# First attention of a six-stage kernel: stacked query parts, keys copied by DMA, values by four heads, division on GpSimd

**Trace summary.** One profiled execution on the slowest core, in us unless ns is written; L12 is line 12 of the kernel. 1 busy time (PEld: TensorE's weight loads), 2 busy tenths in 40 slices (PEclk: granted clock), 3 DMA queues, 4 the chain that ended last, 5 costly groups with the idle time before them and its releaser, 6 DMA issues. The chain is left out here.

```text
span 4630.2 us, 88434 instructions
## 1 busy us (share of the span) xinstructions
PE 3767.1 (81%) x28219; PEld 3357.2 (73%) x28219; DVE 2888.2 (62%) x6907; ACT 2367.9 (51%) x6290; POOL 702.9 (15%) x847
## 2 busy tenths in 40 slices
PE   0499999999999996999999980799566119999989
PEld 0388888888888885777777760798344119899989
DVE  8577767777777775666666660566444774466656
ACT  0377777777777773555555540565222003344433
POOL 0000000000000000111111117222555006000034
PEclk9999999999999997999999995899677559999999
DMA  3700000000000000000000002555110001243333
GB/s 85 215 1 0 0 0 0 0 0 0 0 0 0 0 0 13 0 0 0 0 0 0 0 0 75 164 194 159 30 29 26 0 24 54 65 121 116 116 94 93
DMA packets 124688, 194.05 MB, mean 42 GB/s; under 512 B 20067, under 2 KB 93316, under 8 KB 123602
## 3 DMA queue, kind: packets, MB, share of 16 engines
q1 hardware_dynamic: 87570, 101.15, 7.2%
q0 software_dynamic: 35168, 91.62, 6.9%
q10 hardware_dynamic: 1888, 0.54, 0.1%
HBM read 124.04 MB, written 65.80 MB: 41 GB/s over the span
## 5 line engine op out<-in xcount | busy, mean ns | idle before, releaser
L473 ACT ACTIVATE attn_prob<-ring,attn_neg_max 96x288 f32<-96x288 f32 x777 | 377.8, 491 | 358.2 <-DVE attn_neg_max L517 357.1
L663 ACT ACTIVATE lat_prob<-lring,lat_neg_max 96x96 f32<-96x96 f32 (+2 forms) x795 | 276.0, 413 | 377.8 <-DVE lat_neg_max L696 377.8
L482 ACT ACTIVATE attn_prob<-attn_prob,attn_inv_sum 96x288 f32<-96x288 f32 x774 | 355.8, 528 | 0.2 <-DVE attn_inv_sum L524 0.2
L696 DVE TENSOR_REDUCE lat_neg_max<-lring 96x1 f32<-96x96 f32 (+2 forms) x795 | 234.8, 346 | 170.8 <-PE lring L619 166.7
L124 PE MATMUL ring<-k_t,q_t 128*96 128x288 f32 x777 | 264.2, 340 | 85.4 <-DVE k_t L1092 66.3
L517 DVE TENSOR_REDUCE attn_neg_max<-ring 96x1 f32<-96x288 f32 x777 | 305.6, 443 | 10.0 <-PE ring L126 7.7
L636 PE MATMUL lat_p_o<-lat_prob_t,lv 96*32 96x288 f32 (+2 forms) x1578 | 305.8, 330 | 0.0
L119 DVE TENSOR_TENSOR attn_prob_t<-attn_p_t,attn_prob_t 96x864 fp32r<-96x864 f32 x258 | 270.5, 1049 | 34.6 <-ACT attn_prob_t L115 32.8
L618 PE MATMUL lring<-lk_t,lq_t 128*96 128x96 f32 (+2 forms) x1590 | 265.1, 291 | 3.2 <-ACT t_t L1329 2.5
L1896 ACT ACTIVATE ex_act<-ex_p_g 128x384 f32<-128x384 f32 (+1 forms) x256 | 123.4, 482 | 273.0 <-PE ex_p_u L126 189.5
L124 PE MATMUL attn_p_o<-attn_prob_t,v 96*128 96x288 f32 x771 | 248.8, 323 | 0.0
(11 more groups left out here) (426 smaller groups left out, 12572.0 us busy)
## 6 DMA issues: line engine op xcount, KB each, us to landing
ex_raw<-in_L_ffn_ew POOLq DMA_DIRECT2D x48, 512.0 KB, 4.3
xs<-zero_rows SPq DMA_DIRECT2D x20, 640.0 KB, 8.7
ex_x<-xs SPq DMA_DIRECT2D x32, 384.0 KB, 5.8
ys<-ex_y SPq DMA_DIRECT2D x32, 384.0 KB, 2.6
ex_x<-xs SPq DMA_DIRECT2D x32, 360.0 KB, 5.1
ys<-ex_y SPq DMA_DIRECT2D x32, 360.0 KB, 4.6
sh_x<-rows SPq DMA_DIRECT2D x32, 288.0 KB, 3.7
h<-h SPq DMA_DIRECT2D x4, 1152.0 KB, 12.7
```

Source lines behind the costliest of these rows:

```text
L473: act.activation(self.prob[:, hd % 2, j, 0:n], self.ring[u % len(self.ring)][0:TR, 0:n], ACT.Exp, bias=self.neg_max[:, hd % 2, j:j + 1], a ...
L482: act.activation(p, p, ACT.Copy, scale=self.inv_sum[:, hd % 2, j:j + 1]).then_inc(self.scaled.sem, 1)
L663: act.activation(self.prob[:, hd % 2, self.row[j]:self.row[j] + TR * (j + 1)], self.place(hd, j), ACT.Exp, bias=self.neg_max[:, hd % 2, j: ...
L696: dve.tensor_reduce(self.neg_max[:, hd % 2, j:j + 1], self.place(hd, j), AX.X, ALU.max, negate=True).then_inc(self.max_done.sem, 1)
```

**Starting point.**

| what | value |
|---|---|
| time before, median of 3 (lowest to highest) | 4638.53 us (4634.12 to 4641.95) |
| profiled execution, its span | 4631.74 us, 4630.2 us |
| busy share of the span: PE, DVE, ACT, POOL | 81%, 62%, 51%, 15% |
| busy from 500 to 1000 us, all of it first attention: PE, DVE, ACT, POOL | 474.27, 354.26, 382.30, 5.17 us |
| granted TensorE clock in that stretch | 0.99 of full |
| zeroing of the expert slots in DRAM (SyncE's queue, after the loading of h) | 20 transfers of 640.0 KB |
| highest DMA rate in a fortieth of the span (the second, in which the stage begins) | 215 GB/s |

**Task.**

```python
q = _split_heads(x @ Wq + bq, 16)
k = _split_heads(x @ Wk + bk, 16)
v = _split_heads(x @ Wv + bv, 16)
pattern = jnp.einsum('bhid,bhjd->bhij', k, q) * scale
prob = jax.nn.softmax(pattern, axis=-2)
out = jnp.einsum('bhis,bhid->bhsd', prob, v)
return concat(out) @ Wo + bo        # added to h; x is the layer norm of h
```

**Change tried.** The low part of a head's queries now stands in the 64 rows that were zero, under or over the high part, so that one tile of 128 rows holds both; a score tile takes two matmuls, against keys (high, then low) that stand twice, once in each half. GpSimd makes these copies with four DMAs for each pair of heads, and the projection of a pair is moved one step ahead for it. Values are projected for four heads at a time, and the output projection adds up two pairs in PSUM before VectorE adds it to `h`. GpSimd does the division of the probabilities that ScalarE did. The zeroing of the expert slots moves from SyncE's queue to ScalarE's, ahead of the stage's loop.

```diff
-    def pe_scores(self, pe, b, hd, claim, q, k, mask=None):
+    def scores(self, hd, j):
+
+        return self.ring[(self.use(hd) + j) % len(self.ring)][0:TR, 0:S]
+
+    def pe_scores(self, pe, b, hd, claim, q, k):
         for j in range(NJ):
-            u = self.use(hd) + j
-            claim(pe, b, u)
-            n = self.keys(j)
-            bank = self.ring[u % len(self.ring)]
-            mm = product(pe, bank[0:TR, 0:n], q(hd, j), k(hd, n), True, mask is None)
-            if mask is not None:
-                mm = pe.matmul(bank[0:TR, TR * j:n], mask[0], mask[1], start=False, stop=True)
+            claim(pe, b, self.use(hd) + j)
+            for part in range(2):
+                mm = pe.matmul(self.scores(hd, j), q(hd, j), k(hd, part), start=part == 0, stop=part == 1)
             mm.then_inc(self.scored.sem, 1)
...
+    def pool_scale(self, pool, b, hd):
+        wait(pool, self.inv_done, b, hd + 1)
+        pool.sem_inc(self.inv_seen, 1)
+        for j in range(NJ):
+            p = self.prob[:, hd % 2, j]
+            pool.tensor_scalar(p, p, self.inv_sum[:, hd % 2, j:j + 1], None, ALU.mult).then_inc(self.scaled.sem, 1)
+
+    def pool_steps(self, pool, b, late=None):
+        def step(hd):
+            self.pool_scale(pool, b, hd + 1)
             if hd in (late or {}):
-                late[hd](act, b)
+                late[hd](pool, b)
 
         self.steps(b, step)
...
-    q_t = sb("q_t", [128, 2, 2, 2, S], F32R)
-    k_t = sb("k_t", [128, 2, 2, S], F32R)
-    v = sb("v", [TR, 2, 2, NJ, 3, HD], F32R)
-    o_t = sb("o_t", [128, 2, S], F32)
+    q_t = sb("q_t", [128, 2, 2, S], F32R)
+    k_of_pair = sb("k_of_pair", [128, 2, 2, S], F32R)
+    k_t = sb("k_t", [128, 2, 2, 2, S], F32R)
+    v = sb("v", [TR, 2, 2, NJ, 4, 2, HD], F32R)
+    o_t = sb("o_t", [128, 4, S], F32)
...
-    qk_at = {hd: hd // 2 + 1 for hd in steps if hd % 2 == 0}
-    v_at = {hd: hd // 2 + 1 for hd in steps if hd % 2}
-    X_AT = NH - 3
-    out_at = {hd: hd // 2 - 1 for hd in steps if hd % 2}
+    qk_at = {hd: (hd + 3) // 2 for hd in steps if hd % 2}
+    v_at = {hd: (hd + 2) // 4 for hd in steps if hd % 4 == 2}
+    X_AT = NH - 4
+    out_at = {hd: (hd - 5) // 4 for hd in steps if hd % 4 == 1}
 
     order = []
     for hd in steps:
         order += [("s", hd + 1, j) for j in range(NJ)]
         order += [("q", qk_at[hd]), ("k", qk_at[hd])] if hd in qk_at else []
-        order += [("v", v_at[hd])] if hd in v_at else []
+        order += [("v", v_at[hd], i) for i in range(2)] if hd in v_at else []
         order += [("x", k) for k in range(KD)] if hd == X_AT else []
         order += [("o", out_at[hd], i) for i in range(2)] if hd in out_at else []
 
...
-            sp.wait_ge(zero_done, 1)
-            xs = keep["xs"].rearrange("(n p) d -> n p d", p=128)
-            for i in range(0, xs.shape[0], 5):
-                sp.dma_start(xs[i:i + 5].rearrange("n p d -> p n d"), zero[:, :, :].to_broadcast([128, 5, D])).then_inc(xs_zeroed, 16)
-            sp.wait_ge(xs_zeroed, 16 * (xs.shape[0] // 5))
...
+            def stack_keys(m):
+                def stack(pool, b):
+                    wait(pool, k_low, b, m + 1)
+                    pool.sem_inc(k_seen, 1)
+                    for i in range(2):
+                        for half in range(2):
+                            pool.dma_start(k_t[HD * half:HD * half + HD, m % 2, i], k_of_pair[HD * i:HD * i + HD, m % 2])\
+                                .then_inc(k_stacked[m % 2].sem, 16)
+                return stack
+
+            late = {hd: stack_keys(m) for hd, m in qk_at.items()}
+            stack_keys(KE)(pool, -1)
+            heads.pool_scale(pool, -1, NH)
+            stack_keys(KE + 1)(pool, -1)
+            heads.pool_steps(pool, -1, late)
+            late[6] = lambda pool, b: norm.pool_inverse(pool, eps, minus_half, at_turn(b))
             with pool.Fori(0, B) as b:
-                norm.pool_inverse(pool, eps, minus_half, at_turn(b))
+                heads.pool_steps(pool, b, late)
+            for i in range(2):
+                pool.wait_ge(k_stacked[i].sem, 64 * (KE // 2 * B + 2 - i))
 
...
+            act.wait_ge(zero_done, 1)
+            xs = keep["xs"].rearrange("(n p) d -> n p d", p=128)
+            for i in range(0, xs.shape[0], 5):
+                act.dma_start(xs[i:i + 5].rearrange("n p d -> p n d"), zero[:, :, :].to_broadcast([128, 5, D])).then_inc(xs_zeroed, 16)
+            act.wait_ge(v_zeroed, 4)
...
-            def project_v(m):
+            def project_v(g):
                 def values(pe, b):
-                    u = at_use("v", m)
-                    ring.claim(pe, b, u)
-                    cols = slice(128 * (m % KE), 128 * (m % KE) + 128)
-                    for j in range(NJ):
-                        for k in range(KD):
-                            mm = matmul3(pe, ring.bank(u)[0:TR, 128 * j:128 * j + 128], parts(x_t, k, slice(TR * j, TR * j + TR)),
-                                         parts(wv, k, cols), k == 0, k == KD - 1)
-                    mm.then_inc(v_full.sem, 1)
+                    cols = slice(4 * HD * (g % KV), 4 * HD * (g % KV) + 4 * HD)
+                    for i, tiles in enumerate(halves):
+                        u = at_use("v", g, i)
+                        ring.claim(pe, b, u)
+                        for n, j in enumerate(range(NJ)[tiles]):
...
             def q(b):
                 def parts(hd, j):
+                    m = hd // 2
                     if j == 0 and hd % 2 == 0:
-                        wait(pe, q_low, b, hd // 2 + 1)
-                        wait(pe, k_low, b, hd // 2 + 1)
-                    return tuple(q_t[:, hd // 2 % 2, hd % 2, p, TR * j:TR * j + TR] for p in range(2))
+                        wait(pe, q_low, b, m + 1)
+                        wait(pe, k_stacked[m % 2], b, 64 * (m // 2 + 1))
+                    return q_t[:, m % 2, hd % 2, TR * j:TR * j + TR]
                 return parts
...
             def values(b):
                 def parts(hd, kt):
-                    if hd % 2 == 0 and kt == 0:
-                        wait(pe, v_low, b, hd // 2 + 1)
-                    return tuple(v[:, hd // 2 % 2, p, kt, hd % 2:hd % 2 + 2] for p in range(2))
+                    g = hd // 4
+                    if hd % 4 == 0 and kt == 0:
+                        wait(pe, v_low, b, 2 * g + 2)
+                    first = HD * (2 * (hd % 4) - hd % 2)
+                    return tuple(v_flat[:, g % 2, p, kt, first:first + 2 * HD] for p in range(2))
                 return parts
...
-            def output(m):
+            def output(g):
 
                 def part_of_result(pe, b):
-                    wait(pe, heads.heads_out, b, m + 1)
+                    wait(pe, heads.heads_out, b, 2 * g + 2)
                     for i, tiles in enumerate(halves):
-                        u = at_use("o", m, i)
+                        u = at_use("o", g, i)
                         ring.claim(pe, b, u)
                         for n, j in enumerate(range(NJ)[tiles]):
                             to = ring.bank(u)[0:TR, D * n:D * n + D]
-                            mm = pe.matmul(to, o_t[:, m % 2, TR * j:TR * j + TR], wo[:, m % KE], start=True, stop=m != KE - 1)
+                            for m in range(2 * g, 2 * g + 2):
+                                mm = pe.matmul(to, o_t[:, m % 4, TR * j:TR * j + TR], wo[:, m], start=m % 2 == 0, stop=m % 2 == 1 and m != KE - 1)
                             if m == KE - 1:
                                 mm = pe.matmul(to, ones[:, :], bo[:, :], start=False, stop=True)
                         mm.then_inc(out_done.sem, 1)
                 return part_of_result
...
-            keys = lambda hd, n: tuple(k_t[:, hd // 2 % 2, p, 0:n] for p in range(2))
+            v_flat = v[:, :, :, :, :, :, :].rearrange("p a c j h e d -> p a c j (h e d)")
+            keys = lambda hd, part: k_t[:, hd // 2 % 2, hd % 2, part]
...
                         r = slice(HD * i, HD * i + HD)
-                        ins = biased_low(q_t[r, m % 2, i, 1], ring.bank(at_use("q", m))[r, 0:S], bq[r, m % KE:m % KE + 1], q_t[r, m % 2, i, 0])
+                        other = slice(HD * (1 - i), HD * (1 - i) + HD)
+                        ins = biased_low(q_t[other, m % 2, i], ring.bank(at_use("q", m))[r, 0:S], bq[r, m % KE:m % KE + 1], q_t[r, m % 2, i])
                     ins.then_inc(q_low.sem, 1)
                     wait(dve, k_high, b, m + 1)
-                    biased_low(k_t[:, m % 2, 1], ring.bank(at_use("k", m))[:, 0:S], bk[:, m % KE:m % KE + 1], k_t[:, m % 2, 0])\
+                    biased_low(k_of_pair[:, m % 2, 1], ring.bank(at_use("k", m))[:, 0:S], bk[:, m % KE:m % KE + 1], k_of_pair[:, m % 2, 0])\
                         .then_inc(k_low.sem, 1)
```

More of the change, by code:

```diff
@@ L383, in __init__ @@
         self.inv_sum = sb(name + "_inv_sum", [TR, 2, NJ], F32)
-        self.p_t_all = pb(f"{name}_p_t", [TR, NJ, BANK], F32)
-        self.p_t = [self.p_t_all[:, kt] for kt in range(NJ)]
```

(125 more changed lines are left out.)

56 lines of the change are left out of this document (20 added, 36 removed).

**Predicted.** TensorE was taken to set the attention loop's pace; 1.6 us saved less 0.3 us charged per pair, over 128 pairs, gave about 165 us, less 10 us at the start: about 155 us saved. Predicted 4475 us, between 4400 and 4560.

**After the run.** The kernel now needs 2.7% more time.

The changed kernel took 4764.58 us, median of 4 runs (4760.44 to 4767.55), beside 4640.24 us for the kernel before on the same chip: a ratio of 1.027, 95% interval 1.0252 to 1.0287. It is 124 us slower, where 155 us less were forecast.

The account below looks back on a forecast made before the run.

Parts of the forecast that it names:

- The matmul time removed: Attention loop, TensorE: 6 of 18 score matmuls go, 0.8 us per pair; fewer, wider value matmuls save at least 0.4 us.
- the charge for uneven steps: Attention loop: every fourth step, under 3 us of matmuls, is too short to hide softmax or copies; 0.3 us per pair.
- earlier waiting: Attention loop: TensorE waits 0.64 us per pair, mostly for the keys' low part; earlier projection returns about 0.4 us.
- what it costs GpSimd to issue a copy: Attention loop: 0.54 us per DMA issue; with six divisions and four issues GpSimd needs 4.9 to 6.4 us per pair.
- The forecast's sum: Whole launch: about 155 us saved net, giving 4480 us; the stated prediction is 4475 us.
- the strongest danger: Attention loop: GpSimd's division over 1.5 us a tile makes GpSimd set the pace, about 4700 us; chance of slower 0.07.
- The start: Stage's start: zeroing 12.8 MB competes with loading h and takes 60 us, of which 10 us are charged.
- the 215 of the forecast: Stage's start: assumed rate of 215 GB/s for zeroing 12.8 MB, which then takes 60 us.
- the forecast gain: Whole launch: about 155 us saved net, from about 165 us in the loop less 10 us at the start.

**Why the prediction was wrong.**

**The main cause.** The change's order of steps puts a step with no matmuls beside scores, transposes and values right behind a projection of queries and keys, so that TensorE arrives before the copied keys have landed. In a usual case the scores could start 4.8 us after the first of the four copies was issued, and TensorE had 2.3 us of work for that time. It waits for the keys 82 us in 1000 us of the loop, and 22 of the 41 waits are followed by a stretch at half clock. With the order alone changed (projections a step earlier, one piece of other matmuls in every step), and everything else of the change kept, the kernel took 4616.1 us instead of 4764.6, no wait for the key copies was left and the granted clock of the loop rose from 0.95 to 0.99. That edit gives the copies more time and fills the empty steps at once; the share of each was not separated. With the order of the change but without the copies it took 4660.8 us. So late keys cost about 104 us. About half of that is clock: with twelve useless matmuls issued into the wait the kernel took 4712.8 us, 52 us less, at a clock of 0.98.

**The matmul time removed was right.** The forecast took 1.2 us per pair of heads off TensorE. With the fewer matmuls, and without key copies and GpSimd's division, TensorE was busy 861 of 1000 us in 83 pairs, 10.4 us each, where before it was busy 947 us in 82.7 pairs, 11.5 us: 1.1 us less, at a clock of 0.99 in both.

**The step that failed is the charge for uneven steps.** The forecast gave 0.4 us per pair of earlier waiting back and charged 0.3 us for steps too short to hide the softmax and the copies, so that TensorE would have idled 0.1 us less per pair. Its idle time per pair was 0.64 us before. It rose by 1.3 us, to 1.98 us (155 us in 78.5 pairs), in the changed kernel, and to 1.67 us (139 in 83) even without copies and GpSimd's division. There it ate nearly the whole 1.1 us: that kernel took 4653 us, no better than before, and its loop was only 14 us shorter.

Two terms stand behind this. The forecast worked out what it costs GpSimd to issue a copy, 0.54 us, but gave no time to its landing, a median of 2.9 us from issue. And it put the loss by the clock at nothing: in the changed kernel TensorE was busy 845 us in 78.5 pairs, 10.8 us each instead of the 10.4 at a clock of 0.99, so half clock took back some 0.4 of the 1.1 us. Together, 0.7 us less work and 1.3 us more idle time make about 0.65 us more per pair, where 1.3 us less were forecast. (The forecast's sum comes to about 4480 us and its last line says 4475; nothing hangs on the difference.) The forecast treated TensorE's own work as the length of a step; the waits show that with less of it in a step, the latencies beside it (the exponential of the step's first scores, the high and low parts of the probabilities, the copies of the keys) set the length.

**Where the idle time went, when one wait was removed.** Without copies, the key projection waited 111 us in 1000 us of the loop (105 with the division back on ScalarE too) for a PSUM bank that the exponential of the same step's first score tile frees. A likely reason is that six score matmuls instead of nine bring TensorE to that bank earlier. With a fifth bank, in the kernel without copies and with the division on ScalarE, this wait vanished and the transposes waited 73 us for the probabilities' copies instead (which, split in two for this, also took some 0.3 us longer per head); the time fell by 40 us, from 4653.5 to 4613.9, where the vanished wait came to over 160 us in the whole loop. There the waits stood behind one another, and taking one away lengthened the next.

**The division on GpSimd was named as the strongest danger, and was a small one.** The forecast put a tile at 0.45 to 0.7 us and feared over 1.5; it took 1.00 us. The page "GPSIMD Engine Reference" of the Trainium skill, section "Engine selection", calls one-input elementwise work on GpSimd roughly line-rate, in a row that compares it with VectorE; here 96x288 took 1000 ns on GpSimd, where a 128x288 operation of the same kind took 504 ns on VectorE and the same division 528 ns on ScalarE, so this trace does not agree. Still, with the division back on ScalarE the kernel only fell to 4736.3 us, and the wait for keys only from 82 to 67 us per 1000. GpSimd was busy for 636 of 1000 us, and it did not set the pace. The kernel became slower, but not in the way that was named.

**The start was mis-sized.** 10 us were charged for the zeroing, as competition with the loading of h; the stage starts 29 us later. What was overlooked is that ScalarE itself is held: issuing the 20 DMAs occupied its queue for 39.4 us, while the first part of x waited there. With the zeroing back on SyncE's queue the kernel took 4745.0 us, 20 us less. Why the issuing takes that long was not tested; the DMA engines moved about 385 GB/s for most of it, and not the 215 of the forecast, so they may have held it.

**What stays open.** In the longest wait for the keys GpSimd's queue stood idle for 2.74 us before the copies; this came three times in 1000 us of the changed kernel, and no row says why. The better order of steps took 4616 us, but 4744 us with a fifth PSUM bank: its waits gathered in one place and its clock was 0.90. No run separates the clock's part of the 128 us; an estimate from the busy times (885 us in 78.5 pairs against 895 us in 85.5) is 0.8 us per pair, about 100 us. That the forecast gain can be had from this change was not shown. The best complete variant gained 16 us on the kernel before; its loop gained 58 us, and it still has the late start. That order with the zeroing on SyncE's queue was not run.

**What to carry to other kernels.**

When matmuls are taken out of a software pipeline that TensorE sets the pace of, lay out each step with the time that is left, and look for the step that is shortest behind the one that produces its operands: the saving is worth only what the shortest step can give. Spread the other work so that every step has some, before moving data by a longer way. Count a copy until it has landed, and not only its issue. And count the waits by length as well as by sum: with the better order TensorE idled 105 us in 1000 with four banks and 115 us with five, but with five in waits of up to 2.8 us, a clock of 0.90 instead of 0.99 and 128 us more.

**What the runs showed of the hardware.**

- TensorE's granted clock fell to 0.50 behind single waits of 2.09, 2.36, 2.81, 3.09 and 3.95 us, and stayed at 1.00 behind others of 2.04, 2.32 and 2.40 us, so that the length of a wait alone did not decide it here. The page "TensorE: Matmul & The Clock Gate" of the Trainium skill, section "What's actually happening", knows just these two levels, 1.2 and 2.4 GHz, and the traces agree: matmuls of 288 columns stood 0.24 and 0.13 us apart. How long the low clock lasted differed, from about 3.5 us behind the wait of 3.95 us to about 13.7 us behind that of 2.81 us.
- Work added to a wait made the kernel faster: with twelve matmuls whose results are overwritten, issued into the wait for the keys once in four heads, it took 4712.8 instead of 4764.6 us.
- Four copies of 144 KB issued on GpSimd, 0.53 us each, let the reader start 4.7 to 4.8 us after the first was issued; from issue to landing one took 2.3 to 3.1 us.
- Issuing 20 DMAs of 640 KB took 39.4 us of ScalarE's queue, where the first part of x waited, and 43.0 us of SyncE's before, where x did not wait for it.
